# Feature attention of level 2: from seven staged blocks to one stream over token tiles

## The edit

The seven blocks become one. Step s of a loop works on up to four tiles: projection of tile s, transposes and features of tile s-1, states and outputs of tile s-2, division, transpose and output projection of tile s-3. q and k are projected together, in one matmul of 512 columns. The features are computed from 32 rows each, one pair of heads, with four row groups in turn, each into a bank of its own (128 columns each). States are made with the two sequences, that is the upper and the lower 64 rows, in turn; outputs alternate between the two halves of 64 output rows. One VectorE instruction masks both states of a tile. Squares move from VectorE to ScalarE, all copies of transposes go to ScalarE, and the output bias is added to x by GpSimd.

```diff
@@ -3434,200 +3434,311 @@
 def l2_attn(nc, env, d):
 
     F = 64
+    W = DH + 1
...
-        qk, v_aug = sb("qk", [P, 2, T, D]), sb("v_aug", [P, T, PAIRS, 2 * DH + 1])
-        sq, ssq = sb("sq", [P, 2, T, D]), sb("ssq", [P, 2, T * H])
-        q_T, k_T = sb("q_T", [P, KT, N]), sb("k_T", [P, KT, N])
-        qf_T, kf = sb("qf_T", [P, PAIRS, N]), sb("kf", [P, T, H * F])
-        kv = sb("kv", [P, 2, 2, PAIRS, 2 * DH + 2])
-        nrm, att_T = sb("nrm", [P, T, H]), sb("att_T", [P, KT, N])
+        qk, v_aug = sb("qk", [P, T, 2 * D]), sb("v_aug", [P, T, H, W])
+        sq, ssq = sb("sq", [P, T, 2 * D]), sb("ssq", [P, T, 2 * H])
+        qk_T = sb("qk_T", [P, T, 2, KT, P])
+        feat = sb("feat", [P, 2, 4, 2, KT, P])
+        kv = sb("kv", [P, 2, PAIRS, 2 * W])
+        nrm, att_T = sb("nrm", [P, T, H]), sb("att_T", [P, T, KT, P])
...
                 def _(pool):
-                    for half in range(KT):
+                    for f in range(KT):
                         nc.gpsimd.tensor_tensor(
-                            proj[:, half, :, :], proj[:, half, :, :],
+                            proj[:, f, :, :], proj[:, f, :, :],
...
-                    nc.gpsimd.memset(v_aug[:, :, :, 2 * DH:2 * DH + 1], 1.0).then_inc(placed, 1)
+                    nc.gpsimd.memset(v_aug[:, :, :, DH:W], 1.0).then_inc(placed, 1)
+                    for t in range(T):
+                        nc.gpsimd.tensor_tensor(env.x[:, t, :], env.x[:, t, :], b_rows[:, 3, :],
+                                                ALU.add).then_inc(biased, 1)
...
+                    def features(t):
+                        if t == 0:
+                            pe.wait_ge(placed, KT)
+                        pe.wait_ge(turn_out, t + 1)
+                        if t:
+                            pe.wait_ge(feat_dve, 2 * t)
+                            pe.wait_ge(feat_high, 2 * t)
+                        for f in range(KT):
+                            for n in range(2):
+                                at = (2 * n + f) * P
+                                for g in range(4):
+                                    own_rows = slice(32 * g, 32 * g + 32)
+                                    pair = proj[own_rows, f, 2 * g:2 * g + 2, :]
+                                    turned_rows = qk_T[own_rows, t, n, f, :]
+                                    last = nc.tensor.matmul(
+                                        feats[:, g, at:at + P],
+                                        pair if n == 0 else turned_rows,
+                                        turned_rows if n == 0 else pair, start=True, stop=True)
+                        last.then_inc(feat_done, 1)
...
+                    def key_values(t):
...
+                        for j in range(PAIRS):
+                            for b in range(2):
+                                rows = slice(b * S, (b + 1) * S)
+                                last = nc.tensor.matmul(
+                                    states[:, b, 2 * W * j:2 * W * (j + 1)],
+                                    feat[rows, t % 2, j % 4, 1, j // 4, :],
+                                    v_aug[rows, t, 2 * j:2 * j + 2, :], start=True, stop=True)
+                        last.then_inc(kv_done, 1)
+
+                    def outputs(t):
+                        pe.wait_ge(kv_placed, t + 1)
+                        if t:
+                            pe.wait_ge(o_in, t)
+                        for j in range(PAIRS):
+                            for b in range(2):
+                                last = nc.tensor.matmul(
+                                    outs[b * S:(b + 1) * S, j // 4,
+                                         2 * (j % 4):2 * (j % 4) + 2, :],
+                                    feat[:, t % 2, j % 4, 0, j // 4, b * S:(b + 1) * S],
+                                    kv[:, b, j, :], start=True, stop=True)
+                        last.then_inc(o_done, 1)
+
+                    def turn_outputs(t):
+                        pe.wait_ge(o_in, t + 1)
+                        pe.wait_ge(v_in, min(t + 4, T))
+                        if t:
+                            pe.wait_ge(added, t)
+                        for f in range(KT):
+                            last = nc.tensor.transpose(ps[:, 1, D + f * P:D + (f + 1) * P],
+                                                       env.rows[:, t, f * P:(f + 1) * P],
+                                                       env.ident)
+                        last.then_inc(o_turned, 1)
+
+                    def project(t):
+                        pe.wait_ge(o_out, t + 1)
+                        for k in range(KT):
+                            last = nc.tensor.matmul(ps[:, 1, D:2 * D], att_T[:, t, k, :],
+                                                    wo[:, k, :], start=(k == 0),
+                                                    stop=(k == KT - 1))
+                        last.then_inc(p_done, 1)
+
+                    for s in range(T + 3):
+                        if 1 <= s <= T:
+                            turn(s - 1)
+                        if s < T:
+                            values(s)
+                            queries_keys(s)
+                        if s >= 3:
+                            turn_outputs(s - 3)
+                        if 1 <= s <= T:
+                            features(s - 1)
+                        if 2 <= s <= T + 1:
+                            key_values(s - 2)
+                        if s >= 3:
+                            project(s - 3)
+                        if 2 <= s <= T + 1:
+                            outputs(s - 2)
 
                 @block.scalar
                 def _(act):
-                    for n in range(2):
-                        act.wait_ge(summed, n + 1)
...
+                    def take_feature(t, g):
+                        if t >= 2:
+                            act.wait_ge(o_done, t - 1)
+                        act.wait_ge(feat_done, t + 1)
+                        nc.scalar.activation(
+                            feat[:, t % 2, g, :, :, :],
+                            feats[:, g, :].rearrange("p (n f q) -> p n f q", n=2, f=KT),
+                            ACT.Relu).then_inc(feat_high, 1)
+                        act.wait_ge(feat_high, 2 * t + g - 1)
+                        nc.scalar.add(feat[:, t % 2, g, :, :, :], feat[:, t % 2, g, :, :, :],
+                                      env.tenth).then_inc(feat_act, 1)
+
...
+                    for s in range(T + 3):
+                        if 1 <= s <= T:
+                            take_turned(s - 1)
+                        if s >= 3:
+                            take_outputs(s - 3)
+                        if s < T:
+                            square(s)
+                        if 1 <= s <= T:
+                            take_feature(s - 1, 2)
+                        if s < T:
+                            root(s)
+                        if 1 <= s <= T:
+                            take_feature(s - 1, 3)
 
                 @block.vector
...
+                    for s in range(T + 3):
+                        if s >= 3:
+                            divide(s - 3)
+                        if s < T:
+                            take_values(s)
+                            take_queries_keys(s)
+                        if 1 <= s <= T:
+                            take_feature(s - 1, 0)
+                        if s < T:
+                            reduce_squares(s)
+                        if 1 <= s <= T:
+                            take_feature(s - 1, 1)
+                        if s < T:
+                            normalise(s)
+                        if 2 <= s <= T + 1:
+                            place(s - 2)
+                        if s >= 3:
+                            add(s - 3)
 
```

More of the change, by code:

```diff
@@ L3436, in l2_attn @@
     F = 64
+    W = DH + 1
     mem, sb = scoped(nc, "a2")
     with mem:
-        wq, wk, wv, wo = (sb(n, [P, KT, D]) for n in ("wq", "wk", "wv", "wo"))
+        w_qk, wv, wo = sb("w_qk", [P, KT, 2, D]), sb("wv", [P, KT, D]), sb("wo", [P, KT, D])
         b_rows = sb("b_rows", [P, 4, D])
         proj = sb("proj", [P, KT, HPT, F])
-        qk, v_aug = sb("qk", [P, 2, T, D]), sb("v_aug", [P, T, PAIRS, 2 * DH + 1])
-        sq, ssq = sb("sq", [P, 2, T, D]), sb("ssq", [P, 2, T * H])
-        q_T, k_T = sb("q_T", [P, KT, N]), sb("k_T", [P, KT, N])
-        qf_T, kf = sb("qf_T", [P, PAIRS, N]), sb("kf", [P, T, H * F])
-        kv = sb("kv", [P, 2, 2, PAIRS, 2 * DH + 2])
-        nrm, att_T = sb("nrm", [P, T, H]), sb("att_T", [P, KT, N])
+        qk, v_aug = sb("qk", [P, T, 2 * D]), sb("v_aug", [P, T, H, W])
[4 more added lines that the diff above has]
+        nrm, att_T = sb("nrm", [P, T, H]), sb("att_T", [P, T, KT, P])
         ps = env.ps
         layernorm(nc, env, "a2_ln", env.x, env.h, env.h_T, loads=[
-            (wq[:, :, :], wview(d["L2_attn_Wq"])), (wk[:, :, :], wview(d["L2_attn_Wk"])),
```

(198 more changed lines are left out.)

## The program it belongs to

```python
def _spherical_features(x, projection):
    x_norm = x / (jnp.linalg.norm(x, axis=-1, keepdims=True) + 1e-08)
    proj = jnp.einsum('bhsd,hfd->bhsf', x_norm, projection)
    return jax.nn.relu(proj) + YAT_EPS
...
Q = heads(x @ Wq + bq)
K = heads(x @ Wk + bk)
V = heads(x @ Wv + bv)
Qp = _spherical_features(Q, projection)
Kp = _spherical_features(K, projection)
KV = jnp.einsum('bhsf,bhsd->bhfd', Kp, V)
QKV = jnp.einsum('bhsf,bhfd->bhsd', Qp, KV)
K_sum = jnp.sum(Kp, axis=2)
normalizer = jnp.einsum('bhsf,bhf->bhs', Qp, K_sum)[..., None]
normalizer = jnp.maximum(normalizer, 1e-06)
out = QKV / normalizer
out = jnp.transpose(out, (0, 2, 1, 3)).reshape(b, s, EMBED_DIM)
return out @ Wo + bo
```

## Baseline

| | us |
|---|---|
| median of 3 runs (lowest, highest) | 4003.57 (4003.04, 4003.97) |
| time of the profiled execution, its span | 3999.3 |
| TensorE matmul busy | 3563.1 (89%) |
| VectorE busy | 2160.2 (54%) |
| ScalarE busy | 1691.3 (42%) |
| GpSimd busy | 677.6 (17%) |
| first projection of this attention starts (matmul) | 3130.69 |
| its last addition into x starts | 3296.35 |

### One profiled run, no edit

How to read it: one execution, slowest core, us unless ns; L and a number is a source line. 1 busy time by engine, 2 the same in 40 slices (tenths; PEclk the granted TensorE clock), 3 DMA queues, 4 the chain that set the end, 5 groups by cost and what they waited for, 6 DMA issues and landing times. The chain is left out here.

```text
span 3999.3 us, 90805 instructions
## 1 busy us (share of the span) xinstructions
PE 3563.1 (89%) x39312; PEld 2534.5 (63%) x39312; DVE 2160.2 (54%) x4272; ACT 1691.3 (42%) x3060; POOL 677.6 (17%) x324
## 2 busy tenths in 40 slices
PE   6999999688897979999869997999998699999975
PEld 4776776566665668778645554777776485555554
DVE  4666666555544257776545574556555423323336
ACT  3767767322222257777534452444444201111222
POOL 1767767111000000000111011010110000000001
PEclk8999999799999989999979998999999869999986
DMA  2111111101110425344010001111110002220520
GB/s 67 44 35 51 36 35 35 42 11 37 37 37 0 163 70 178 106 133 150 15 47 0 1 0 46 55 55 37 55 55 3 22 1 96 98 85 16 201 74 15
DMA packets 156726, 224.29 MB, mean 56 GB/s; under 512 B 39863, under 2 KB 136051, under 8 KB 156220
## 3 DMA queue, kind: packets, MB, share of 16 engines
q1 hardware_dynamic: 156348, 218.73, 16.5%
HBM read 217.65 MB, written 1.05 MB: 55 GB/s over the span
## 5 line engine op out<-in xcount | busy, mean ns | idle before, releaser
L3011 POOL TENSOR_TENSOR x_sc<-x_sc,h_T 128x2048 f32<-128x2048 f32 (+1 forms) x105 | 442.0, 4248 | 228.3 <-ACT h_T L3222 228.3
L2827 ACT ACTIVATE x_sc<-x_sc,x_nb 128x2048 f32<-128x2048 f32 (+1 forms) x112 | 210.7, 1881 | 297.6 <-DVE x_sc L2876 297.5
L2876 DVE SCALAR_TENSOR_TENSOR x_sc<-ps,x_nb,x_cap 128x2048 f32<-128x2048 f32 (+1 forms) x112 | 246.2, 2198 | 49.3 <-PE ps L2768 49.3
L3296 DVE TENSOR_TENSOR x_most<-x_most,ps 128x512 f32<-128x512 f32 (+1 forms) x352 | 234.8, 685 | 59.4 <-PE ps L3128 33.8
L1630 ACT ACTIVATE s1i_both<-ps,s_less,s_rs_s 128x64 f32<-128x64 f32 x624 | 214.0, 426 | 41.6 <-DVE s_less L1741 41.6
L3201 ACT COPY x_sc<-ps 128x1024 f32<-128x1024 f32 x192 | 179.2, 943 | 91.0 <-PE ps L3128 53.1
L3215 ACT ACTIVATE x_sc<-x_sc 128x2048 f32<-128x2048 f32 (+1 forms) x112 | 200.7, 1792 | 24.9 <-POOL x_sc L3011 20.8
L3084 PE MATMUL ps<-x_wv,x_ctx_T 128*128 128x256 f32 (+1 forms) x832 | 204.5, 388 | 0.0
L2739 PE MATMUL ps<-x_ctx_T,x_wk 128*128 128x401 f32 (+1 forms) x512 | 200.0, 517 | 1.5 <-PEq L44 1.5
L3076 PE MATMUL ps<-x_ctx_T,x_wk 128*128 128x401 f32 (+1 forms) x512 | 197.6, 524 | 3.4 <-POOL x_v L3040 3.4
L2747 PE MATMUL ps<-x_wv,x_ctx_T 128*128 128x256 f32 (+1 forms) x832 | 197.7, 379 | 0.0
(11 more groups left out here) (537 smaller groups left out, 7279.3 us busy)
## 6 DMA issues: line engine op xcount, KB each, us to landing
x_ctx_T<-in_ctx_T SPq DMA_DIRECT2D x32, 1601.0 KB
s1i_ctx_T<-in_ctx_T SPq DMA_DIRECT2D x16, 1601.0 KB, 7.2
x3i_ctx_T<-in_ctx_T SPq DMA_DIRECT2D x16, 1601.0 KB, 6.6
s1i_ctx_n<-in_ctx SPq DMA_DIRECT2D x16, 1536.0 KB
x3i_ctx_n<-in_ctx SPq DMA_DIRECT2D x16, 768.0 KB
h<-in_ctx SPq DMA_DIRECT2D x12, 896.0 KB
e_w<-in_L_attn_W SPq DMA_DIRECT2D x8, 1024.0 KB
rows<-in_ctx SPq DMA_DIRECT2D x12, 640.0 KB
```

The costliest lines, as they stand in the source:

```text
L2827: nc.scalar.activation(x, x, ACT.Square, scale=DH ** -0.5, bias=nb[0:keys, 0:1]).then_inc(squared, 1)
L2876: nc.vector.scalar_tensor_tensor(out=slot[0:keys].rearrange("p r m h j q -> p (r m h) (j q)")[:, :, 0:width], in0=score_banks[0:keys].rear ...
L3011: return eng.tensor_tensor(x, x, most_of, ALU.subtract)
L3296: ins = nc.vector.tensor_tensor(best[0:keys, rs], best[0:keys, rs], score_banks[0:keys, rs, :, j, :], ALU.max)
```

## On the chip

New time over old: 0.9843, so faster.

The changed kernel takes 3943.55 us (median of 4 runs, 3935.09 to 3951.22) against 4003.31 us for the kernel before beside it. The medians are 60 us apart, 1.5%; the ratio on record is 0.9843, with a 95% interval of 0.9822 to 0.9865. The profiled execution took 3941.47 us, with a span of 3939.7 us; in it TensorE's matmuls were busy for 3514.5 us, VectorE for 2144.6, ScalarE for 1700.9 and GpSimd for 681.5.

What follows compares the result with a forecast made beforehand. TensorE was taken to bound the old attention, a chain over TensorE and VectorE each new step. Six full steps (78 us) and five partial ones (38) made 116 us instead of 166, so 3954 us, range 3928 to 3990.

Steps and rivals of the forecast that it cites:

- 32-row features: Features of a tile: 32 records in the form that took 1.17 us in another sublayer, against 3.5 us before.
- Halves in turn: States: two row groups in turn should overlap, 2 to 3 us a tile at the full clock, against 6.2 before.
- The chain of a step: One attention step: TensorE's and VectorE's work in sequence, 10.7 us at the full clock, about 13 at the expected clock.
- TensorE's front half: Start of a step's chain: transposes 1.0, copy 0.7, q and k projection 1.7, turning outputs 0.5, features 1.2 us.
- VectorE's normalisation and mask: In a step's chain, between features and outputs: VectorE's features, squares, normalisation and mask, about 4.0 us.
- The term that was mis-sized: the clock: Attention steps: long projections between short matmuls hold the clock near 0.75, so a step takes about 13 us.
- The six steps that it calls full: Six full steps of the attention's loop, at about 13 us each: 78 us.
- The five partial steps: The five partial steps of the attention's loop: some 38 us together.
- the strongest rival: Attention: clock 0.5 throughout, row groups not overlapping; step 20 us, attention 180, kernel 4018; no own chance, slower 0.05.
- its first half: First part of the strongest rival, in the attention: the clock stays at 0.5 throughout; no chance of its own given.

## Review

### Why the prediction was right, and where a size was off

The forecast was 3954 us in a range of 3928 to 3990; 3943.55 was measured. The forecast saving was 49 us, the measured one 60.

**What the saving is made of.** The attention fell from 166.1 to 100.3 us. Two things make up the saving: cheaper forms of the small matmuls (their order, and features over 32 rows), and tiles that are in work at the same time. The main single cause is the order of the small matmuls: with states and outputs taking the upper and lower halves in turn, and nothing else changed, the kernel before fell from 166.1 to 137.7 us in its attention; with that order alone put back, the changed kernel's attention rose from 100.3 to 130.9. Where the features take 128 rows, the order makes 23.7 us (113.4 to 137.1). So it is worth 24 to 31 us of the attention (19 to 26 by the medians of the whole kernel). The second cause is that several tiles are in work at once: the stream with all the old matmul forms took 137.1 us, 29.0 less than before.

There are two ways from 166.1 to 100.3 through the runs. One is the order 28.4 us (to 137.7), the stream 24.3 (to 113.4), 32-row features 13.1 (to 100.3); the other is the stream 29.0 (to 137.1), 32-row features 6.2 (to 130.9), the order 30.6 (to 100.3). So the matmul forms bring 37 to 42 us, the stream 24 to 29. "The stream" stands here for all else that changed with it, such as q and k in one projection and the squares on ScalarE; none of that was tried alone.

**How the order pays.** In the kernel before, the granted clock of the block of states and outputs was 0.52, and 0.54 with the halves in turn: its gain is that of shorter matmuls. In the changed kernel it is not only that. With the old order put back a step took 13.8 us at a clock of 0.75, where the changed kernel's, of 9.6 and 11.1 us, have 1.00 and 0.85. At the full clock the old order adds 1.1 us to a step (13.14 against 12.05, both with features over 128 rows). So of the 3.5 us by which a step grew, as an estimate from these rows, a third is the longer matmuls and the rest the lower clock.

**Halves in turn.** The prediction said that two row groups in turn should overlap, and that states come to 2 to 3 us a tile at the full clock. Measured: 1.98 us at the full clock, against 3.34 with the old order put back. At the low clock they fell from 6.21 to 3.63 us, which is a factor of 1.7 too. The Trainium skill, page "TensorEngine Tiling (Array Packing)", section "Theoretical Speedup", puts the gain at up to 2 for a small dimension of 64; the trace agrees, with 1.7. Whether it is the products or the loads of the weights that overlap, these records do not tell apart.

**32-row features.** The price of 1.17 us for 32 records was read from another sublayer with the same form, and the features of a tile took 1.1 us; over 128 rows they took 3.7 at the same clock.

**The chain of a step.** The prediction added up TensorE's front half, VectorE's normalisation and mask, and the outputs: 10.7 us at the full clock. Periods (from the outputs of one tile to those of the next) at a clock of 0.99 to 1.00 took 9.6 us, and TensorE waits for VectorE's mask just ahead of the outputs, as the chain has it. The sum was 1.1 us too long for a step. VectorE's part is 3.7 us where 4.0 was put, features and outputs each 1.1 where 1.2 and 1.1 were put.

**The term that was mis-sized: the clock.** The prediction expected a level near 0.75 in the steps and made 10.7 into 13 us. The six steps that it calls full took 63.4 us, 10.6 each, instead of 78, at a clock of 0.89: the clock cost 1.0 us a step where 2.3 was put. Of the 14.6 us that the six steps were put too long, this is 8, and the chain at the full clock the other 6.6. States took 1.98 us, the full clock's price, in the slow periods too; it was mostly the outputs and what stands right behind them that fell towards the low level, in every second period, at a cost of 1.5 us. The five partial steps were put at 38 us and took 36.9 (18.2 + 18.7). So the attention was forecast 16 us too long, 116 instead of 100.3. The kernel's time came out nearer, 10 us under the forecast, in part by luck: in the profiled executions the code around the attention took some 6 us longer than before.

**Where the strongest rival fell.** It let the clock stay at 0.5 throughout and the row groups not overlap, for 180 us. The row groups did overlap, by the factor of 1.7, and the clock was 0.84. Something near its first half can be had: with one tile in flight, and all forms of the matmuls as in the changed kernel, the clock was 0.56, the attention took 218.6 us and the kernel 4057.8, slower than before. Of the 118 us more, 69 are idle time of TensorE and 49 the same matmuls at the lower clock. What keeps the change from it is the work of the other tiles between two steps of a tile.

**Left open.** What follows the attention took 5.7 us longer than before in the profiled execution, in code that the change does not touch (702.5 to 708.2). It is not shown to come from the change: with nothing but the order of the small matmuls changed in the kernel before, the same code took 709.8, and in the other runs 705.6 to 712.3. Of the stream's 29.0 us, 16.2 are idle time of TensorE (27.6 to 11.4) and 12.8 its busy time, at a clock of 0.84 instead of 0.70. How the barriers and VectorE's normalisation of 18 us share the first, and what raised the clock, was not measured apart.

### What to carry to other kernels

Where matmuls use half or a quarter of the array's rows or columns, order them so that neighbours lie in different row or column groups: here two swapped loops gave 28 us of 166 without any other change. (The states of the two row halves went into banks of their own, before the swap too; nothing else was tried.) Fusing stages pays through the tiles that are in flight (the same single block with one tile in flight took 118 us more), so price a step by its longest chain over all engines and see that each wait in it has another tile's work in front of it. And when a change makes matmuls cheaper, look at the granted clock before and after: it can take part of the gain or add to it.

### What the hardware showed that was not expected

In the kernel before, the block of states and outputs starts at a high clock, 0.88 over its first 3.1 us. Then the clock falls to the lower level (1.2 GHz) and stays there to the end of the block, while TensorE's records leave no gap:

```profile
3209.90:3213.00 3.10, 3.09 (x30) 3.10 (x30) 0.00 (x0) 0.00 (x0) 0.00 (x0) 0.88 0.01 3
...
3213.00:3280.00 67.00, 67.00 (x481) 66.13 (x480) 13.32 (x53) 0.00 (x0) 0.00 (x0) 0.50 0.00 1
```

With the halves in turn the block's clock was 0.54, little better. The Trainium skill, page "TensorE: Matmul & The Clock Gate", Part 1, says that the throttled state is the default and that activity releases it. Here the lower level held for 67 us, from 3213 to 3280, while the records stood without gaps; so records that follow each other closely did not bring the full clock back.

Dearer matmuls can keep the clock up: with features over 128 rows the clock was 1.00 in four periods of 12.05 us on end, while with the cheaper ones it fell to 0.85 in every second period, 9.6 and 11.1 us. Of the 2.6 us that a tile's features cost more, 1.6 remained in the time (13.1 / 8). The same shows with one half after the other: the clock of the attention was 0.84 with the dearer features and 0.71 with the cheaper ones, and the cheaper ones saved only 6.2 us there (137.1 to 130.9). Why the clock does so, no run shows.
